# First attention: one stack per head in rows 0 to 48 instead of two heads in two halves of the rows

## The diff under test

Each head gets columns of its own, in rows 0 to 63 of stacks that are twice as wide; rows 64 and up are cleared but not used. Both products of a head's score are issued one after the other, and the maxima are taken head by head. The stacks are cleared as 32-bit words, after the values' buffers and their ones. One transfer fills the rows of all four heads of a group, and the queries' side goes out on one queue, the keys' side on the other (before, each queue served one half of the rows).

```diff
 HALF_ROWS = 64
+TWO_ONES = 1.0 + 0x3F80 / 2.0 ** 23
...
-
-
-def stack_place(g, i):
-
...
+        qs = sb("a_qstack", [P, HA * W], BF16)
+        ks = sb("a_kstack", [P, HA * S], BF16)
         halfmax = sb("a_halfmax", [P, MAXIMA, KC])
         negm = sb("a_negm", [P, MAXIMA])
...
-        MAX_ORDER = [(FULL * i + block) * KC + c for pair in range(0, GROUP, 2) for block in range(FULL)
-                     for c in range(KC) for i in (pair, pair + 1)] + [(MAXIMA - 1) * KC + c for c in range(KC)]
...
-            return [("max", n // GUARD + 1, MAX_ORDER[n % GUARD]) for n in range(lo, hi)]
+            return [("max", n // GUARD + 1, n % GUARD) for n in range(lo, hi)]
...
 
-        def part_to_stacks(queue, part, g, b):
+        shift = qs[SHIFT_ROW:SHIFT_ROW + 1, :].rearrange("a (i g n) -> a g i n", g=NG, n=W)
+
+        def part_to_stack(queue, part, g, side):
 
             queue.wait_ge(parts_out[part], 32)
-            for stack, side, terms, n in ((qs, 0, TERMS_Q, W), (ks, 1, TERMS_K, S)):
-                for t in range(len(terms)):
-                    if terms[t] == part:
-                        at = b * HALF_ROWS + DA * t
-                        rows = stack[at:at + DA, :].rearrange("r (j g n) -> r g j n", g=NG, n=n)
-                        src = part_scr[side, part, :, 0:n].rearrange("(j b g r) n -> r b g j n", b=2, g=NG, r=DA)
-                        queue.dma_start(rows[:, g], src[:, b, g]).then_inc(stacks_in[g], 16)
-
-        def shifts(queue, g, b):
+            stack, terms, n = ((qs, TERMS_Q, W), (ks, TERMS_K, S))[side]
+            for t in range(len(terms)):
+                if terms[t] == part:
+                    rows = stack[DA * t:DA * t + DA, :].rearrange("r (h n) -> r h n", h=HA)
+                    src = part_scr[side, part, :, 0:n].rearrange("(h r) n -> r h n", r=DA)
+                    queue.dma_start(rows[:, g:HA:NG, :], src[:, g:HA:NG, :]).then_inc(stacks_in[g], 16)
+
+        def shifts(queue, g, heads):
 
             queue.wait_ge(m_ready, g + 1)
-            at = b * HALF_ROWS + SHIFT_ROW
-            shift = qs[at:at + 1, :].rearrange("a (j g n) -> a g j n", g=NG, n=W)[:, g]
-            own = negmt[GROUP * FULL:MAXIMA, :].rearrange("a (j b n) -> a b j n", b=2, n=OWN)
-            for i in range(b, GROUP, 2):
-                queue.dma_start(shift[:, i // 2, 0:FULL * P], negmt[FULL * i:FULL * (i + 1), :]).then_inc(m_in, 16)
-            queue.dma_start(shift[:, :, FULL * P:W], own[:, b]).then_inc(m_in, 16)
+            for i in heads:
+                queue.dma_start(shift[:, g, i, 0:FULL * P], negmt[FULL * i:FULL * (i + 1), :]).then_inc(m_in, 16)
 
         def sync(sp, load_next):
             tokens = x.rearrange("(t p) d -> p t d", p=P)
...
             for part in range(3):
                 part_to_dram(part)
-                part_to_stacks(sp, part, 0, 0)
+                part_to_stack(sp, part, 0, 0)
             for part in range(3):
-                part_to_stacks(sp, part, 1, 0)
-
+                part_to_stack(sp, part, 1, 0)
             for g in range(NG):
-                for b in range(1 if g == 0 else 2):
-                    shifts(sp, g, b)
+                if g == 0:
+                    shifts(sp, 0, range(0, GROUP // 2))
+                else:
+                    shifts(sp, g, range(GROUP))
+                sp.dma_start(shift[:, g, :, FULL * P:W], negmt[GROUP * FULL:MAXIMA, :]).then_inc(m_in, 16)
                 if g == 0:
                     for later in range(2, NG):
                         for part in range(3):
-                            for b in range(2):
-                                part_to_stacks(sp, part, later, b)
+                            for side in range(2):
+                                part_to_stack(sp, part, later, side)
                     load_next()
...
-            nc.gpsimd.memset(qs[:, :], 0.0).then_inc(zeroed, 1)
-            nc.gpsimd.memset(ks[:, :], 1.0).then_inc(zeroed, 1)
             nc.gpsimd.memset(vs[:, :, :, :], 0.0)
             nc.gpsimd.memset(vmix[:, :, :], 0.0)
-            nc.gpsimd.memset(den_only[:, :], 0.0).then_inc(zeroed, 1)
-            pool.wait_ge(zeroed, 3)
+            nc.gpsimd.memset(den_only[:, :], 0.0).then_inc(values_zeroed, 1)
+            pool.wait_ge(values_zeroed, 1)
 
             nc.gpsimd.memset(vs[:, :, :, DA:DA + 1], 1.0)
             nc.gpsimd.memset(vmix[:, :, DA:DA + 1], 1.0)
             nc.gpsimd.memset(den_only[:, DA:DA + 1], 1.0).then_inc(ones_set, 1)
+            nc.gpsimd.memset(qs[:, :].bitcast(F32), 0.0).then_inc(zeroed, 1)
+            nc.gpsimd.memset(ks[:, :].bitcast(F32), TWO_ONES).then_inc(zeroed, 1)
             for step in range(2):
                 for side, n in ((0, W), (1, S)):
...
             for g in range(2):
                 for part in range(3):
-                    part_to_stacks(act, part, g, 1)
-            shifts(act, 0, 1)
+                    part_to_stack(act, part, g, 1)
+            shifts(act, 0, range(GROUP // 2, GROUP))
...
                     t, c = i // KC, i % KC
                     for hd in range(GROUP) if t == MAXIMA - 1 else (t // FULL,):
-                        at, h = stack_place(g, hd)
+                        h = head(g, hd)
                         rows, q0 = (slice(hd * OWN, (hd + 1) * OWN), FULL * P) if t == MAXIMA - 1 else (slice(0, P), t % FULL * P)
-                        last = nc.tensor.matmul(gbank(n)[rows, :], qs[at:at + SHIFT_ROW, h * W + q0:h * W + q0 + rows.stop - rows.start],
-                                                ks[at:at + SHIFT_ROW, h * S + c * BANK:h * S + (c + 1) * BANK], start=True, stop=True,
+                        last = nc.tensor.matmul(gbank(n)[rows, :], qs[0:SHIFT_ROW, h * W + q0:h * W + q0 + rows.stop - rows.start],
+                                                ks[0:SHIFT_ROW, h * S + c * BANK:h * S + (c + 1) * BANK], start=True, stop=True,
                                                 skip_group_check=True)
                     last.then_inc(g_filled, 1)
                 else:
                     pe.wait_ge(negm_ready, g + 1)
                     nc.tensor.transpose(gbank(n)[0:MAXIMA, 0:P], negm[:, :], ident).then_inc(g_filled, 1)
 
-            def score(g, kt, pair):
-
-                if kt == 0 and pair == 0:
+            def score(g, kt, hd):
+                n = (g * KT + kt) * GROUP + hd
+                if kt == 0 and hd == 0:
                     pe.wait_ge(m_in, NDMA_SHIFT * (g + 1))
+                in_last = n - LAST_GROUP
+                if in_last < 2 and n >= 2:
+                    pe.wait_ge(exped, n - 1)
+                elif in_last > 2:
+                    pe.wait_ge(exped, n - 2)
+                h = head(g, hd)
+                dst = score_tile(n)
                 for c in range(C):
-                    for hd in (pair, pair + 1):
-                        n = (g * KT + kt) * GROUP + hd
-                        in_last = n - LAST_GROUP
-                        if c == 0 and in_last < 2 and n >= 2:
-                            pe.wait_ge(exped, n - 1)
-                        elif c == 0 and in_last > 2:
-                            pe.wait_ge(exped, n - 2)
-                        at, h = stack_place(g, hd)
-                        last = nc.tensor.matmul(score_tile(n)[:, c * BANK:c * BANK + CHA],
-                                                ks[at:at + HALF_ROWS, h * S + kt * P:h * S + (kt + 1) * P],
-                                                qs[at:at + HALF_ROWS, h * W + c * CHA:h * W + (c + 1) * CHA], start=True, stop=True)
-                        if c == C - 1:
-                            last.then_inc(scored, 1)
...
                     before = (g - (kt == 0), (kt - 1) % KT) if g or kt else None
                     maxima(0)
                     score(g, kt, 0)
+                    score(g, kt, 1)
...
@@ -626,6 +617,7 @@
                         g_step("turn", g + 1, 0)
                     maxima(3)
                     score(g, kt, 2)
```

More of the change, by code:

```diff
@@ L120, in head @@
     return NG * i + g
-def stack_place(g, i):
-    return i % 2 * HALF_ROWS, i // 2 * NG + g
 def raw_source(k, part, w_qk, w_v):
@@ L199, in first_attention @@
         cos_part, sin_part, rest = (work[:, n * 2 * S:(n + 1) * 2 * S].rearrange("p (k n) -> p k n", k=2) for n in range(3))
-        qs = sb("a_qstack", [P, HA // 2 * W], BF16)
-        ks = sb("a_kstack", [P, HA // 2 * S], BF16)
+        qs = sb("a_qstack", [P, HA * W], BF16)
+        ks = sb("a_kstack", [P, HA * S], BF16)
         halfmax = sb("a_halfmax", [P, MAXIMA, KC])
@@ L214, in first_attention @@
         const_in, rope_in, w_in, x_in = sem("a_const_in"), sem("a_rope_in"), sem("a_w_in"), [sem("a_x_in0"), sem("a_x_in1")]
-        eps_set, zeroed, ones_set, idle_set = sem("a_eps_set"), sem("a_zeroed"), sem("a_ones_set"), sem("a_idle_set")
+        eps_set, zeroed, values_zeroed, ones_set, idle_set = sem("a_eps_set"), sem("a_zeroed"), sem("a_values_zeroed"), sem("a_ones_set"), sem("a_idle_set")
```

(32 more changed lines are left out.)

## The program it belongs to

```python
x = L0_attn_x                                    # 4 x 1024 x 128
xn = _layernorm(x, axis=-1)
x = x + _L0_attn_ref(xn, w_q, w_k, w_v, w_o) + _L0_ffn_ref(xn, ...)

def _L0_attn_ref(x, w_q, w_k, w_v, w_o):
    N_HEAD = 16
    d = H // N_HEAD                              # 8
    q = (x @ w_q.T).reshape(B, S, N_HEAD, d)
    k = (x @ w_k.T).reshape(B, S, N_HEAD, d)
    v = (x @ w_v.T).reshape(B, S, N_HEAD, d)
    q = _apply_rope(q, cos, sin)
    k = _apply_rope(k, cos, sin)
    scores = jnp.einsum('bqhd,bkhd->bhqk', q, k) / math.sqrt(d)
    coefs = jax.nn.softmax(scores, axis=-1)      # over all keys
    coefs = jnp.where(causal[None, None], coefs, 0.0)
    out = jnp.einsum('bhqk,bkhd->bqhd', coefs, v).reshape(B, S, H)
    return out @ w_o.T
```

## Baseline

| what | value |
|---|---|
| time, median of 3 | 822.25 us (821.52 to 822.7) |
| the profiled execution: its own time, and the span of its slowest core | 822.53 us, 821.0 us |
| TensorE, VectorE, ScalarE busy over the span | 730.9, 579.5, 568.4 us |
| 50 to 60 us: TensorE, VectorE, ScalarE busy, granted clock | 7.80, 8.01, 3.42 of 10 us, 0.59 |
| 60 to 110 us: the same | 45.95, 37.31, 26.75 of 50 us, 0.77 |
| 110 to 160 us: the same | 45.29, 28.85, 32.66 of 50 us, 0.81 |
| 160 to 186 us: the same | 21.90, 2.66, 21.21 of 26 us, 0.84 |
| 0 to 186 us, TensorE's waits for the exponentials ahead of score products into a_pS (L532 after L479) | 3.5 us in 14 waits |
| 0 to 186 us, TensorE's waits for the reductions (L511 after L412) | 5.4 us in 13 waits |

### Its profile

The page is one execution under the profiler, slowest core; times in us unless marked ns, Lnnn a source line. Parts: engine busy times, 40 slices in busy tenths (PEclk is TensorE's granted clock), DMA queues, the critical chain, the costliest instruction groups (busy, mean ns, idle before and its releaser), DMA issues.

```text
span 821.0 us, 30613 instructions; the slowest of 8 cores (804.1 to 821.0 us)
## 1 busy us (share of the span) xinstructions
PE 730.9 (89%) x10536; PEld 446.0 (54%) x10537; DVE 579.5 (71%) x993; ACT 568.4 (69%) x1149; POOL 363.2 (44%) x334
## 2 busy tenths in 40 slices
PE   4889999888998999989999899898989898989976
PEld 2223333235565665656666566565656665556653
DVE  4967776208887886878768977777977666766843
ACT  3315555777788786887867878788777777568733
POOL 8212213434574444554526455365453634534340
PEclk9557788889999999999989999999999999799979
DMA  4227000017565464654536645465554745325510
GB/s 109 91 57 226 6 1 4 27 37 220 169 189 154 131 188 116 194 166 128 164 110 173 188 130 154 131 190 166 141 154 119 210 117 151 100 76 166 138 48 14
DMA packets 91037, 103.64 MB, mean 126 GB/s; under 512 B 11268, under 2 KB 80900, under 8 KB 90628
## 3 DMA queue, kind: packets, MB, share of 16 engines
q1 hardware_dynamic: 90292, 101.09, 43.9%
q10 hardware_dynamic: 596, 0.61, 0.3%
HBM read 24.06 MB, written 1.55 MB: 31 GB/s over the span
## 4 chain that ended last, share of the span: by engine, by line
PE 65%; issue 9%; DVE 8%; ACT 7%; DMA 5%; SPq 4%; POOL 1%; DVEq 0%; ACTq 0%; POOLq 0%
PE pqk L1308 10%; PE pattn L1387 7%; PE pscore L1359 6%; PE py L1398 6%; PE pqk L1338 5%; PE a_pacc L569 5%; PE a_pG L511 3%; DMA rinv<-rinvc 3%; PE pattn L1372 3%; PE px L1443 2%; PE a_pS L532 2%; PE pqk L1406 2%; PE px L1406 2%; PE px L1422 2%; PE pscore L1351 2%
## 5 line engine op out<-in xcount | busy, mean ns | idle before, releaser
L929 POOL TENSOR_TENSOR prob<-prob,rec 128x320 f32<-128x320 f32 (+2 forms) x96 | 105.0, 1094 | 294.2 <-DVE rec L1046 294.2
L925 POOL TENSOR_TENSOR rot<-rot,swp 128x640 f32<-128x640 f32 (+5 forms) x96 | 145.5, 1515 | 14.8 <-DVE swp L1010 14.8
L1010 DVE TENSOR_TENSOR rot<-raw,table 128x640 f32<-128x640 f32 (+5 forms) x96 | 101.5, 1057 | 31.8 <-ACT raw L1184 31.8
L479 ACT ACTIVATE a_work<-a_pS 128x544 f32<-128x544 f32 x118 | 67.9, 623 | 65.5 <-PE a_pS L532 64.9
L1021 DVE SCALAR_TENSOR_TENSOR qkn<-rinv,rot 128x640 f32<-128x640 f32 (+5 forms) x96 | 86.7, 904 | 28.3 <-DMA rinv<-rinvc 26.0
L1192 ACT ACTIVATE lnss<-pqk,epsc 128x320 f32<-128x320 f32 (+5 forms) x96 | 50.2, 523 | 79.1 <-PE pqk L1338 78.2
L1028 DVE TENSOR_REDUCE negm<-pscore 128x5 f32<-128x320 f32 (+2 forms) x96 | 46.0, 480 | 68.9 <-PE pscore L1359 68.0
L1308 PE MATMUL pqk<-x_high,wqk_high 128*128 128x320 f32 (+5 forms) x192 | 78.9, 411 | 15.0 <-DVE x_low L962 11.9
L412 DVE TENSOR_REDUCE a_halfmax<-a_pG 128x1 f32<-128x512 f32 x102 | 67.9, 688 | 24.9 <-PE a_pG L511 22.8
L1010 DVE TENSOR_TENSOR swp<-swp,table 128x640 f32<-128x640 f32 (+5 forms) x96 | 78.8, 821 | 5.4 <-DMA swp<-raw 5.3
L1398 PE MATMUL py<-ot,wo 128*128 128x320 f32 (+4 forms) x192 | 79.2, 496 | 0.8 <-ACT ot L1218 0.8
(11 more groups left out here) (163 smaller groups left out, 1582.9 us busy)
## 6 DMA issues: line engine op xcount, KB each, us to landing
swp<-raw SPq DMA_DIRECT2D x112, 160.0 KB, 2.2
rinv<-rinvc SPq DMA_DIRECT2D x112, 160.0 KB, 2.8
vb<-va SPq DMA_DIRECT2D x52, 192.0 KB, 2.7
raw_w<-in_w_qk SPq DMA_DIRECT2D x48, 128.0 KB, 2.4
vb<-va SPq DMA_DIRECT2D x32, 128.0 KB, 2.3
raw_w<-in_w_v SPq DMA_DIRECT2D x24, 128.0 KB, 2.5
wo<-in_w_oB SPq DMA_DIRECT2D x24, 128.0 KB
swp<-raw SPq DMA_DIRECT2D x16, 192.0 KB, 2.9
```

The costliest lines, as they stand in the source:

```text
L479: nc.scalar.activation(prob[:, n % NPROB, :].rearrange("p (c n) -> p c n", c=C), chunks(score_tile(n)), ACT.Exp, scale=SCALE_A).then_inc(e ...
L925: nc.gpsimd.tensor_tensor(rot[:, u % 2, :, 0:n], rot[:, u % 2, :, 0:n], swp[:, u % 2, :, 0:n], ALU.add).then_inc(rotated, 1)
L929: nc.gpsimd.tensor_tensor(prob_view(u), prob_view(u), by_column(rec, u), ALU.mult).then_inc(prob_ready, 1)
L1010: nc.vector.tensor_tensor(dst[:, u % 2, :, 0:n], src[:, u % 2, :, 0:n], table[:, which:4:2, lo:hi], ALU.mult).then_inc(done, 1)
```

## Forecast, written ahead of the run

TensorE was taken to bound the kernel from about 50 to 177 us. Some 14 us of serial products, about half hidden, left about +7 us over the kernel before, for 828.5 us, with a range of 820 to 839 us.

## Timing with the edit

The kernel now needs 6.7% more time.

The changed kernel takes 877.22 us (median of 4, 874.24 to 879.32) against 821.88 us before, measured beside it: a ratio of 1.0675, with a 95% interval of 1.0637 to 1.0714. It is slower by about 55 us. In some executions of any of these kernels the cores of one die run at a lower clock and take some per cent longer; the ratios leave such executions out. The profiled execution of the changed kernel has a span of 876.4 us on its slowest core (core 0), where before had 821.0 us.

A forecast was written before the change was run, and what follows sets the result against it.

The forecast's parts named there:

- the cost that the forecast named: In the loop over the groups, score and maxima products one at a time: some 14 us on TensorE, about +7 us left.
- TensorE sets the pace where the change acts: From about 50 to 177 us TensorE bounds the kernel: busy 45.95 of 50 us from 60 to 110 us.
- serial columns: In 64 bursts of products, lost overlap costs 0.25 us each for 48, about 0.12 for 16; about half hides.
- the products cost only somewhat more where the clock is at half: In the bursts of the loop, the some 14 us on TensorE become somewhat more at half clock; no size given.
- the clears and the transfers are off the path: Before the loop, clears finish by about 17 us and TensorE reaches the stacks after about 47 us; neither moves the end.
- The way named for the other side: In the loop's bursts, waits bound, all serial time hides and ScalarE restarts earlier: 819 us; chance of faster 0.14.

## Review

### Why the prediction named the right side by luck and missed the size

The measured 877 us lie far outside 820 to 839 us. The main cause is one that the forecast did not have: TensorE's granted clock stays at half, 1.2 GHz, from about 55 us to about 190 us, and on the slowest core to 238 us, the end of the first attention. Slower was the right side by luck: the cost that the forecast named can't be measured, and the one that it left out made the whole difference. With nothing changed but the rows that the products cover, 128 in place of 48 and 64, the changed kernel took 819.99 us, 0.9961 of the time before (0.9915 to 1.0007).

- That TensorE sets the pace where the change acts: right, and more so after it. From 60 to 160 us it is busy 100 of 100 us.
- That serial columns (the products one after the other, not two side by side) add some 14 us, of which half hide, and leave +7 us: this was the whole sum (822.25 and 7 make 829.3 us, where 828.5 was named), and it was mis-sized. The serial order costs nothing that can be measured. Where the clock is full on both sides, two groups took 55.67 us in the changed kernel over 128 rows (from turn to turn, a turn being the product that transposes a group's maxima; 79.71 to 135.38 us on its core 3) and 55.66 us before (79.26 to 134.92 us on core 4 of before). TensorE was busy 53.65 us of the one and 51.03 us of the other: what the overlap gave to the columns, 2.6 us, the waits had taken back.
- That the products cost only somewhat more where the clock is at half: this is the step that failed. The forecast took the clock of before as given (0.77 to 0.81 on the slowest core, as high as 1.00 on others) and priced the products with it. But the change to the products changed the clock, a term that the forecast put at nothing. In the changed kernel two groups took 95.8 us from turn to turn (94.94 to 190.74 us on core 0) against 60.9 us before (81.75 to 142.68 us). Over the whole loop, from the first product on the stacks to the first of the layers, it is 59.9 us more on this core (127.3 us before, 187.2 us now), and on the other seven 171 to 172 us now against 119 to 130 us.
- That the clears and the transfers are off the path: right. The clears took 3.73 and 6.93 us as before, the loop began 0.8 us later, and the kernel over 128 rows, which has both, is not slower than before.
- The way named for the other side, that all the serial time hides and the kernel ends at 819 us: this did happen to the serial time, as the 819.99 us over 128 rows show, but the clock outweighed it.

Signs of it stood in the profile of before, on its core 0:

```profile
25.00:45.00 20.00, 17.23 (x68) 3.94 (x64) 18.89 (x32) 3.68 (x5) 5.42 (x3) 0.51 0.37 115
54.00:62.00 8.00, 7.17 (x53) 2.90 (x52) 6.08 (x10) 2.94 (x6) 1.84 (x5) 0.50 0.25 69
```

The clock was 0.51 from 25 to 45 us, when the first maxima were made with 8 rows each, four products side by side, although TensorE was busy 17.23 of those 20 us. It was at 0.50 again from 54 to 62 us, with TensorE busy 7.17 of 8 us, until 58.6 us in products of 48 and 64 rows alone. A busy engine at half clock, with few rows at work, was there to be read.

In the changed kernel the clock did come up once. On core 0 it was 0.50 from 46 to 50 us and 1.00 from 52 to 54 us, behind eight 128-row products that fill a wait (47.30 to 50.92 us), and 0.50 again by 56 us, once the loop's products of 48 and 64 rows had begun. The kernel over 128 rows kept its 1.00 there with TensorE idle as much. The Trainium skill, in "TensorE: Matmul & The Clock Gate", Part 1, says that the clock gate depends on how busy the array has been and that "the default state is throttled, and activity releases the throttle". The trace agrees for those eight products; but from 60 us on being busy did not release it: TensorE was busy 100 of 100 us at a clock of 0.50.

The end of the changed kernel's loop fits. Seven of the eight cores, such as core 1, are back at 1.00 by about 192 us, when the maxima of the last group are done and the 128-row products of the values make up more of the work; on core 0 the clock stayed at 0.50 till about 238 us, which is why it is the slowest (876.4 against 852.4 to 863.4 us). Why core 0 alone stayed is open.

### What to carry to other kernels

Before products are packed or unpacked, ask what the change does to TensorE's granted clock, not only to its columns: look for stretches where the engine is fully busy and the clock is at half, and note how many rows work there. A product with few rows can be widened with rows of zeros, where the operands have them, at no cost in columns; here it took the ratio to before from 1.0675 to 0.9961. A clock that is lost at the start of a phase is worth curing at once: here it stayed lost for 130 us and more.

### What the runs showed of the hardware

- In the changed kernel score and maxima products of 64 and 48 rows, back to back with 128-row products of the values between them, kept TensorE 100% busy for 100 us at 1.2 GHz without raising the clock. Widening either the scores or the maxima to 128 rows raised it to 1.00 by about 80 us.
- The same products ran for 60 us at the full clock on seven of eight cores when the scores and maxima up to 80 us alone had been widened; the eighth fell to 0.50 at about 89 us and stayed there till about 170 us. So what keeps the clock is less than what raises it. At the very start of the loop, before the first products of the values, the changed kernel lost a clock of 1.00 on core 0 (1.00 from 52 to 54 us, 0.67 from 54 to 56, 0.50 from 56 on).
- Not settled: with scores and maxima in different halves of the rows the clock rose from 0.50 to 1.00, and whether their overlap or the use of the upper half raised it was not told apart.
- On the kernel before, cores 0, 1, 6 and 7 were granted 0.81 from 110 to 160 us and cores 2 to 5 1.00; with scores and maxima one after the other over 128 rows all eight had 1.00. The Trainium skill, in "TensorE: Matmul & The Clock Gate", Part 1, tells of a limit by current that takes a whole die to 13/16 (81.2%). The value agrees with the 0.81; the whole die doesn't, as two cores of each die had it in this stretch and two had not, and the measurement decides. That the limit is what gave the 0.81 is not shown here.
